# A graph kernel with an fp32 gather table built first, and table lookups with one-hots as TensorE's weights

**Profiler page.** One profiled execution on the slowest core, in us unless ns is written; L12 is line 12 of the kernel. 1 busy time (PEld: TensorE's weight loads), 2 busy tenths in 40 slices (PEclk: granted clock), 3 DMA queues, 4 the chain that ended last, 5 costly groups with the idle time before them and its releaser, 6 DMA issues.

```text
span 2663.0 us, 45897 instructions
## 1 busy us (share of the span) xinstructions
PE 1912.5 (72%) x13316; PEld 1590.2 (60%) x13316; DVE 1633.6 (61%) x5020; ACT 1275.7 (48%) x3986; POOL 1515.0 (57%) x1585
## 2 busy tenths in 40 slices
PE   4477778877877788887554342888889888888860
PEld 3355556655666566666443332777778777777760
DVE  5666666666676667787433452666665554555667
ACT  2566666665666666786332542455553222222223
POOL 0466666666666666665555666655655656556500
PEclk9699898899989998998765555577787877788895
DMA  4566656666433333334243433766676767677631
GB/s 117 161 161 150 168 149 168 150 161 163 112 108 108 109 107 107 108 106 129 81 133 85 102 97 99 200 190 193 184 196 182 200 185 192 189 201 208 178 125 49
DMA packets 367315, 386.87 MB, mean 145 GB/s; under 512 B 68070, under 2 KB 297107, under 8 KB 367057
## 3 DMA queue, kind: packets, MB, share of 16 engines
q1 hardware_dynamic: 297874, 250.76, 36.7%
q0 software_dynamic: 62720, 129.76, 16.2%
q10 hardware_dynamic: 6462, 3.34, 0.5%
HBM read 288.93 MB, written 91.97 MB: 143 GB/s over the span
## 4 chain that ended last, share of the span: by engine, by line
PE 36%; DVE 19%; another core or an unknown queue 15%; issue 14%; ACT 11%; DVEq 3%; SPq 1%; DMA 1%; ACTq 1%; POOL 0%; POOLq 0%
PE bank L1607 9%; PE bank L1001 5%; PE bank L1592 4%; PE bank L1584 3%; PE bank L1285 3%; DVEq L746 3%; PE bank L1294 2%; PE bank L1258 2%; DVE ring L1158 2%; PE bank L1298 2%; DVE ring L1168 2%; ACT ring L945 2%; PE bank L1594 1%; DVE ring L1173 1%
## 5 line engine op out<-in xcount | busy, mean ns | idle before, releaser
L928 POOL DMA_INDIRECT gtab<-ring,idx x784 | 759.9, 969 | 493.1 <-issue 225.6
L1046 POOL DMA_INDIRECT ra<-ptab,gis x784 | 746.5, 952 | 456.8 <-remote 222.7
L1001 PEld LDWEIGHTS bank<-ring 128*128 128x128 f32 x1568 | 285.4, 261 | 217.9 <-issue 187.6
L1001 PE MATMUL bank<-ring 128*128 128x78 f32 x1568 | 282.9, 342 | 174.4 <-issue 157.2
L1285 PE MATMUL bank<-wm,ring 128*128 128x128 f32 x1568 | 259.6, 298 | 72.1 <-issue 68.1
L1434 ACT ACTIVATE ring<-bank,attb 128x4 f32<-128x4 f32 x134 | 35.7, 267 | 548.1 <-remote 325.6
L1285 PEld LDWEIGHTS bank<-wm,ring 128*128 128x128 f32 x1568 | 235.1, 208 | 104.0 <-issue 93.0
L1607 PE MATMUL bank<-ring 128*128 128x130 f32 x1312 | 244.7, 337 | 66.8 <-issue 61.1
L1059 ACT ACTIVATE ring<-bank 128x512 f32<-128x512 f32 x196 | 116.4, 594 | 350.8 <-remote 332.6
L1298 PEld LDWEIGHTS bank<-identb,ra 128*128 128x128 bf16 x2352 | 160.4, 103 | 179.5 <-issue 179.0
L1607 PEld LDWEIGHTS bank<-ring 128*128 128x128 f32 x1312 | 209.8, 238 | 85.0 <-issue 78.0
(11 more groups left out here) (285 smaller groups left out, 3990.4 us busy)
## 6 DMA issues: line engine op xcount, KB each, us to landing
ring<-in_edge_attr SPq DMA_DIRECT2D x196, 256.0 KB
ring<-gtab SPq DMA_DIRECT2D x89, 393.0 KB
gtab<-ring SPq DMA_DIRECT2D x36, 687.8 KB
ra<-in_edge_weight SPq DMA_DIRECT2D x132, 128.0 KB
rt<-srcm SPq DMA_DIRECT2D x134, 125.0 KB
ring<-gtab SPq DMA_DIRECT2D x49, 327.5 KB
ring<-reld SPq DMA_DIRECT2D x196, 78.0 KB
ring<-gtab SPq DMA_DIRECT2D x49, 262.0 KB
```

Source lines behind the costliest of these rows:

```text
L928: G.indirect_dma_start(out=gtab[group_of(i)][:, :], out_offset=bass.IndirectOffsetOnAxis(ap=idx[:, n, i:i + 1], axis=0), in_=row[i % NE][: ...
L1001: k = T.matmul(bk[:, 256:256 + W], row[i % NE][:, n, 0:H], od2[i % NO2][:, n, :], start=(first and n == 0), stop=(n == 3), skip_group_chec ...
L1046: G.indirect_dma_start(out=gp[i % NGP][:, n, :], out_offset=None, in_=ptab[:, :], in_offset=bass.IndirectOffsetOnAxis(ap=gis[:, n, i:i + 1 ...
```

**Old kernel.**

| what | value |
|---|---|
| median of 3 runs | 2668.94 us (2664.21 to 2669.72) |
| the profiled execution | 2664.92 us, span 2663.0 us |
| busy over the span | TensorE 72%, VectorE 61%, ScalarE 48%, GpSimd 57% |
| 700 to 1000 us (edge stage): busy of 300 us | TensorE 240.2, VectorE 203.5, ScalarE 190.1, GpSimd 188.5; DMA 38% |
| 1330 to 1664 us (between the two): busy of 334 us | TensorE 130.1, VectorE 133.3, ScalarE 119.0, GpSimd 210.5 |
| 1900 to 2200 us (lookup stage): busy of 300 us | TensorE 257.7, VectorE 176.1, ScalarE 108.2, GpSimd 181.2; DMA 70% |
| chain of waits, share of the span | TensorE 36%, VectorE 19%, an unknown queue 15%, issue 14%, ScalarE 11% |

**Task.**

```python
# N = 6250 nodes, E = 100000 edges, 128 features, dst sorted
def gnn(x, src, dst, distances):
    radial = gaussians(distances)                              # 50 values per edge
    h = silu(concat([x[src], x[dst], radial]) @ Wm1 + bm1)     # Wm1: (128+128+50) x 128
    h = silu(h @ Wm2 + bm2)
    out = segment_sum(h @ Wm3 + bm3, dst, N)
    u = silu(concat([x, out]) @ Wu1 + bu1) @ Wu2 + bu2
    return silu(u @ Wi1 + bi1) @ Wi2 + bi2

def attention(x, src, dst, edge_attr):                         # edge_attr: 100000 x 128
    xt = logmap0(x)
    w = sigmoid(concat([xt[src], xt[dst], edge_attr]) @ att_w.T + att_b)
    s = xt + segment_sum(xt[src] * w, src, N) \
           + segment_mean(edge_attr, src, N) + segment_mean(edge_attr, dst, N)
    return proj(expmap0(s))

x = layernorm(x + gnn(x, src, dst, edge_weight))
x = layernorm(x + attention(x, src, dst, edge_attr_128))
```

**Change tried.** P becomes one fp32 table of 128 columns, its twelve matmuls per chunk become four fp32 ones, and the first bias moves from Q into the activation. The prologue builds P right behind the transposes, four blocks at a time, then Q; GpSimd's gathers wait for P and the indices alone, and have six buffers where they had four. In the lookup stage the one-hot becomes the weights (twelve bf16 matmuls of 128 columns where there were three of 512), so that the result has edges on partitions; VectorE masks it by four instructions and writes it beside the product of edge_attr and the attention weights; ScalarE sums both in one accumulation and applies the sigmoid. The broadcast load of the mask's row, the ten TensorE records per chunk that summed over partitions and moved the logit, and a wait of TensorE's result for the sigmoid go.

```diff
-NE, NGP, NOD, NST = 8, 4, 4, 8
+NE, NGP, NOD = 8, 6, 4
...
-        ptab, qtab = dr("ptab", [NP, 3 * H], bf16), dr("qtab", [NP, H])
+        ptab, qtab = dr("ptab", [NP, H]), dr("qtab", [NP, H])
...
         def prologue_pe(e):
...
+                q = t - 1
+                if q >= 0:
+                    e.wait_ge(s["pt5"], 16)
+                    e.wait_ge(s["xtc"], q + 1)
+                    e.wait_ge(s["pv"], q - 1)
+                    for j in range(min(4, NB - 4 * q)):
+                        b = 4 * q + j
+                        i = T.matmul(banks[(0, 7)[q % 2]][:, j * P:(j + 1) * P], xT[:, b * P:(b + 1) * P], wm1a[:, 0, :],
+                                     start=(j == 0), stop=True, skip_group_check=True)
+                    i.then_inc(s["pp"], 1)
...
+            for q in range(13):
+                e.wait_ge(s["qv"], q - 3)
+                for j in range(min(4, NB - 4 * q)):
+                    b = 4 * q + j
+                    i = T.matmul(banks[1 + q % 4][:, j * P:(j + 1) * P], xT[:, b * P:(b + 1) * P], wm1a[:, 1, :], start=(j == 0),
+                                 stop=True, skip_group_check=True)
+                i.then_inc(s["qp"], 1)
...
-            for q in range(25):
-                bk, nq = banks[1 + q % 4], min(2, NB - 2 * q)
-                e.wait_ge(s["p2a"], q - 3)
-                for j in range(nq):
-                    b = 2 * q + j
-                    T.matmul(bk[:, j * 256:(j + 1) * 256], xT[:, b * P:(b + 1) * P], wm1a[:, :, :], start=(j == 0),
-                             stop=False, skip_group_check=True)
-                    i = T.matmul(bk[:, j * 256 + 128:j * 256 + 256], onesb[:, :], bias3[:, 0, :], start=False, stop=True,
-                                 skip_group_check=True)
-                i.then_inc(s["pq"], 1)
...
         def rows_act(e, i):
...
-                    look(e, "lgt", i - 2)
                     for n in range(4):
-                        k = S.activation(prod[i % NPR][:, n, 0:H], prod[i % NPR][:, n, 0:H], ACT.Identity,
-                                         accum_out=lgs[i % 2][:, n:n + 1])
+                        k = S.activation(prl[i % NPR][:, n, :], prl[i % NPR][:, n, :], ACT.Identity, accum_out=lgs[i % 2][:, n:n + 1])
                     k.then_inc(lk["dot"], 1)
+                    look(e, "dot", i)
+                    S.activation(row[i % NE][:, :, H:H + 1], lgs[i % 2].rearrange("p (s o) -> p s o", o=1), ACT.Sigmoid,
+                                 bias=attb[:, :]).then_inc(s["lb"], 1)
...
         def rows_dve(e, r):
...
                 if i >= C1:
-                    k.then_inc(s["dm"], 1)
+                    bk = banks[(1, 2)[i % 2]][:, :].rearrange("p (s m) -> p s m", s=4)
+                    look(e, "prd", i)
+                    for n in range(4):
+                        V.scalar_tensor_tensor(out=v[:, n, H:H + NM], in0=iota[:, 0:NM], scalar=srcm[:, n, i:i + 1], in1=bk[:, n, 0:NM],
+                                               op0=ALU.is_equal, op1=ALU.mult)
+                    V.tensor_copy(v[:, :, H + NM:H + NM + 3], bk[:, :, NM:NM + 3]).then_inc(s["dm"], 1)
                     return
...
         def layer_pool(e):
-            settled(e)
+            e.wait_ge(s["tp"], 13 * 16)
+            e.wait_ge(s["r2"], 3)
+            e.wait_ge(s["b3"], 48)
+            e.wait_ge(s["rb"], 1)
+            e.wait_ge(s["c1"], 5)
+            e.wait_ge(s["r3"], 5)
...
-                    S.activation(h1[i % 2], banks[(1, 5)[i % 2]][:, :], ACT.Silu).then_inc(s["h1"], 1)
+                    S.activation(h1[i % 2], banks[(1, 5)[i % 2]][:, :], ACT.Silu, bias=bcol[:, 3:4]).then_inc(s["h1"], 1)
...
                     for n in range(4):
-                        for u in range(3):
-                            k = T.matmul(bk[:, n * P:(n + 1) * P], v[:, n, u * H:(u + 1) * H], identb[:, :], start=False,
-                                         stop=(u == 2), skip_group_check=True)
+                        k = T.matmul(bk[:, n * P:(n + 1) * P], v[:, n, :], ident, start=False, stop=True, skip_group_check=True)
                     k.then_inc(s["h1p"], 1)
...
             def look_load(i):
...
                                 (lkr[j][NQ:P, :], reld[i:i + 1, :].to_broadcast([W, ME])),
-                                (lkm[j][0:NM, :], srcm[i:i + 1, :].to_broadcast([NM, ME])),
                                 (tw[j][NQ:P, NM:NM + 3], bpar[bass.ds(window(SP, i), W), :])):
...
-                    V.scalar_tensor_tensor(out=lmk[i % NMK], in0=lkm[i % NLK], scalar=pcol, in1=banks[(1, 2)[i % 2]][:, :],
-                                           op0=ALU.is_equal, op1=ALU.mult).then_inc(lk["msk"], 1)
...
         def rest_pe(e):
...
-                    for j, w in enumerate((tw[i % NLK], tw2[:, 0, :], tw2[:, 1, :])):
-                        k = T.matmul(banks[(1, 2)[i % 2]][:, :], w, lkr[i % NLK], start=(j == 0), stop=(j == 2), skip_group_check=True)
+                    e.wait_ge(s["dm"], i - 1)
+                    for n in range(4):
+                        for j, w in enumerate((tw[i % NLK], tw2[:, 0, :], tw2[:, 1, :])):
+                            k = T.matmul(banks[(1, 2)[i % 2]][:, n * P:(n + 1) * P], lkr[i % NLK][:, n * P:(n + 1) * P], w,
+                                         start=(n == 0 and j == 0), stop=(j == 2), skip_group_check=True)
...
-                    for n in range(4):
-                        T.matmul(row_bank(i)[:, 384 + n:385 + n], lmk[i % NMK][:, n * P:(n + 1) * P], onec, start=False, stop=True,
-                                 skip_group_check=True)
-                    T.matmul(row_bank(i)[:, 384:388], ident, lgs[i % 2], start=False, stop=True, skip_group_check=True).then_inc(
-                        lk["lgt"], 1)
```

More of the change, by code:

```diff
@@ L250, in gnn_kernel @@
         b21 = sb("b21", [P, 1])
-        bcol = sb("bcol", [P, 3])
+        bcol = sb("bcol", [P, 4])
         vbc = sb("vbc", [P, H])
-        bias3 = sb("bias3", [P, 4, H], bf16)
+        bias3 = sb("bias3", [P, 3, H], bf16)
         bm2r = sb("bm2r", [P, 4, H], bf16)
@@ L283, in gnn_kernel @@
         bm3r = take(ra, [H])
-        relrow, qrow, mrow = [take(ra, [2, ME], bf16) for _ in range(3)]
-        mds0 = take(ra, [4, M])
+        ra.off = NB * (H + 2) + FREE
+        brow, bres, bpart = take(ra, [3, H])[0:1], take(ra, [2, 3 * H])[0:1], take(ra, [3, 3 * H], bf16)[0:1]
         mn, mx, bs = take(ra, [2]), take(ra, [2]), take(ra, [2])
         bsr = take(ra, [2, P])
-        lims, limok = take(ra, [2, M])[0:1], take(ra, [2, M])[0:1]
         ones1 = take(ra, [1])
[L290 to L293, removed]
+        assert ra.off <= NB * (H + 2) + FREE + NGP * 4 * H
+        ra.off = NB * (H + 2) + FREE + NGP * 4 * H
+        relrow, qrow = [take(ra, [2, ME], bf16) for _ in range(2)]
+        stp, stq = [[take(ring, [4, H]) for _ in range(13)] for _ in range(2)]
+        mds0 = take(ring, [4, M])
+        lims, limok = take(ring, [2, M])[0:1], take(ring, [2, M])[0:1]
         ring.off = 0
@@ L335, in prologue_sp @@
                 SP.dma_start(reld[m0:m0 + n, :], relrow[0:n, m0 // P, :]).then_inc(s["rd"], 16)
-            e.wait_ge(s["relrow"], 4)
+            for q in range(13):
+                nq = min(4, NB - 4 * q)
+                e.wait_ge(s["qv"], q + 1)
+                SP.dma_start(qtab[4 * q * P:(4 * q + nq) * P, :].rearrange("(i p) f -> p i f", p=P), stq[q][:, 0:nq, :]).then_inc(
+                    s["tq"], 16)
+            e.wait_ge(s["relrow"], 3)
             for n, m0 in SPANS:
                 SP.dma_start(srcq[m0:m0 + n, :], qrow[0:n, m0 // P, :]).then_inc(s["rd"], 16)
-                SP.dma_start(srcm[m0:m0 + n, :], mrow[0:n, m0 // P, :]).then_inc(s["rd"], 16)
@@ L351, in gnn_kernel @@
-        PT = [32 * ((25 - i + NST - 1) // NST) for i in range(NST)]
-        def tables_done(e):
[L354 to L362, removed]
+        LD, RI = 14 * 16, 3 * 16
+        PT = 16
+        def tables_done(e):
+            e.wait_ge(s["tp"], 13 * 16)
+            e.wait_ge(s["tq"], 13 * 16)
@@ L364, in prologue_act @@
         def prologue_act(e):
             S.dma_start(cst[:, :], A["consts"][:, 0:NCST]).then_inc(s["cst"], 16)
-            S.dma_start(lims.rearrange("o a m -> o (a m)"), A["consts"][0:1, NCST:NCST + 2 * M]).then_inc(s["lim"], 16)
[L367 to L371, removed]
+            for j in range(4):
+                S.dma_start(x_sb[:, 12 * j:12 * j + 12, :], A["x"][12 * j * P:(12 * j + 12) * P, :].rearrange(
+                    "(b p) f -> p b f", p=P)).then_inc(s[f"pt{j}"], 16)
@@ new lines, in prologue_act @@
+            e.wait_ge(s["zx"], 1)
+            S.dma_start(x_sb[0:N - FULL * P, FULL, :], A["x"][FULL * P:N, :]).then_inc(s["pt4"], 16)
+            S.dma_start(lims.rearrange("o a m -> o (a m)"), A["consts"][0:1, NCST:NCST + 2 * M]).then_inc(s["lim"], 16)
+            for t in range(14):
+                q = t
+                if q < 13:
+                    nq = min(4, NB - 4 * q)
+                    e.wait_ge(s["xt"], q + 1)
```

(80 more changed lines are left out.)

118 lines of the change are left out of this document (38 added, 80 removed).

**Predicted.** The prediction took TensorE to bound the lookup and edge stages, with GpSimd next in the lookup stage. Lookup -150, edge +45 and prologue -20 summed to -125 us, giving 2545 us, range 2440 to 2640.

**After the run.** Slower: a run takes 2.1% more time than it did.

The changed kernel takes 2725.1 us (median of 9 runs, 2703.62 to 2740.53) where the kernel before takes 2669.97 us in the same comparison: a ratio of 1.0209, 95% interval 1.0179 to 1.0239. It is slower, by 1.8 to 2.4%. The profiled execution took 2691.0 us (span 2689.2 us), the shortest of its runs, so the trace shows the smaller part of the loss: 26.2 us.

What follows compares the result with a forecast made beforehand.

Steps and rivals of the forecast that it cites:

- TensorE bounds the lookup stage and loses 1.77 us of work per tick: Lookup stage: TensorE, busy 258 of 300 us, sets the 6.42 us tick; its work falls 1.77 us to about 4.65.
- GpSimd then takes over at 5.0 us, and the tick becomes 5.3 us: -150 us: Lookup stage: four scatters with issue gaps need 5.0 us; a 5.3 us tick saves 1.1 us over 134 ticks, -150 us.
- the chain of the new reads: Lookup stage, experiments' second theory: one-hot reads lengthen the chain over TensorE, VectorE and ScalarE; tick above 6 us; no chance given.
- The edge stage pays +45 us: Edge stage: four fp32 matmuls replacing twelve bf16 cost +0.47 us a tick; buffers and smaller rows leave +0.23, +45 us.
- The prologue gives -20 us: Prologue: with P built first and no splitting into parts, the pipeline's first ticks come earlier, an estimated -20 us.
- The way to the slower side: Whole kernel: edge stage +92 us, lookup stage only -54 us, prologue 10 us, about 2697 us; chance of slower 0.10.

**Why the prediction was wrong.**

The prediction said 2545 us, faster; measured were 2725.1 us against 2669.97, a ratio of 1.0209. The main cause is in the lookup stage. The change makes a lookup tick's work on TensorE shorter than the four scatters that GpSimd issues for it, so that the scatters of one tick more often follow on those of the last without a gap (274 of 521 of them stand fifth or later in a run, 212 of 540 before), and in a run of back-to-back indirect DMAs, from about the fifth on, TensorE, ScalarE and SyncE are held up: TensorE stands still over 0.35 us at a time, with nothing to wait for, for 186.3 us of the stretch from 1664 to 2550 us where it did so for 47.4 us before. The change put into the kernel before without its new table and prologue costs as much (1.0232 of its time). With a stretch of 1.57 us free of DMAs put ahead of each chunk's four scatters, and nothing else touched, the held-up time is 0.4 us and the changed kernel takes 0.9866 of the kernel before instead of 1.0209. The same pause in the kernel before leaves it where it was, at 1.0016.

- *TensorE bounds the lookup stage and loses 1.77 us of work per tick.* That the work falls held, by a smaller size: TensorE's busy time per tick went from 257.7/46.75 = 5.51 us to 196.2/44 = 4.46 us, -1.05 us. That TensorE's work set the tick did not: with half of each chunk's scatters left out and TensorE's work as it was, the kernel before fell from 6.42 to 4.29 us a tick (TensorE's granted clock rose from 0.79 to 1.00 of full speed there). Over the whole stage TensorE's busy time went from 734.5 to 596.3 us, -138 us, and the hold-ups took that back, 186.3 - 47.4 = +139 us. On top of them TensorE stood idle for 37 us more, which makes the stage's +37.6 us; that part is not told apart. ScalarE, which is held up too, and GpSimd, which waits for it, may have part in it.
- *GpSimd then takes over at 5.0 us, and the tick becomes 5.3 us: -150 us.* This is the step that failed. 5.04 us is what GpSimd's four scatters need, 4 x 1.26 us, and it was taken as a bound that costs nothing to the others. But GpSimd's unbroken DMAs slowed the very engines that feed it: one tick took 4.1 us, the next one 9.1, and the mean was 6.82 us, over the 6.42 us of before. What GpSimd kept up here without holding the others up is four DMAs and a gap: with the 1.57 us gap the tick was 6.35 us, hardly less than 6.42 us (gaps between 0.94 and 1.57 us were not tried). The row that told of it stood in the profile before: "issue" was most of TensorE's idle time in this stage, 29.5 us of it ahead of one matmul line in 47 pieces of up to 1.1 us (below: which line waited, what ended the wait, us in total, times, longest), and the prediction took it for a sign that TensorE bounds the stage.

```profile
PE bank L1607 <- issue: 29.5, 47, 1.1
```

- *Is it the chain of the new reads instead?* No. With half of a chunk's scatters left out the changed kernel's tick fell to 4.00 us with the same chain. There VectorE, busy 292.8 of 300 us with the masks that the change gives it, is the next bound, and the kernel before with the same half took 4.29 us: what the change is worth with GpSimd out of the way is 0.29 us a tick, 37 us in the times of the whole kernel (2384.04 against 2421.13), not 150.
- *The edge stage pays +45 us.* It paid nothing: 1223.9 us before, 1216.2 after. Four fp32 matmuls took 1.26 us a tick and the twelve bf16 ones 1.10 us, +0.16 us where +0.47 was taken from another fp32 line, with longer records (298 against 280 ns) and more idle time ahead of them (0.29 against 0.13 us a tick); and the pace there was unchanged (198 against 199 gathers in 300 us).
- *The prologue gives -20 us.* It gave -5.4 us. The gathers start 38.7 us earlier, but behind 24 of them back to back the end of the prologue comes late: VectorE's copy of a matmul that is done at 70.7 us starts at 82.34 us, 1 us behind the last gather. This looks like the same hold-up, but it is seen in the trace alone; no run took it away.
- *The way to the slower side (about 2697 us: a full +92 us in the edge stage and a small gain in the lookup stage).* The time lay there, but not for that reason: the lookup part alone, put into the kernel before, took 1.0232 of its time.

Open is what it is in the chip that such a run occupies. The recorded end of a DMA is no guide to it: in the run of eight DMAs that starts at 1926.72 us the last record ends at 1936.87 us and TensorE's last late start comes at 1938.11 us, 1.24 us behind it. The Trainium skill says on the page "Perfetto Trace Analysis", section "DMA Instruction — SWDGE (GPSIMD)", that the profiler's end of such an instruction is where its last descriptor has been generated and not where the data have moved. The trace agrees: the packets of GpSimd's queue move until 1937.81 us, 0.94 us behind the record, and the last late start is 0.30 us behind them. No run here shows which of the two, descriptors or data, does the holding. Open is also why the same position in a run holds the kernel before up less (at the seventh DMA of a run one of TensorE, ScalarE and SyncE is held up for 0.35 of the time, in the changed kernel for 0.69); so the longer runs explain only part of the rise from 47.4 to 186.3 us.

**What to carry to other kernels.**

Before you count on GpSimd's indirect DMAs as the next bound at full pace, look at how many come back to back now, and at "issue" idle time on the other engines: if it sits in the second half of the runs, making the other engines faster can lengthen the runs and be paid back, as here. Here four scatters and then 1.57 us without any kept the others free, 0.94 us did not; fewer such DMAs (two a chunk, which left out half of the rows, took the tick from 6.8 to 4.0 us) were worth far more than less work on TensorE. An added pause on the engine that seems to bound is a cheap test for this.

**What the runs showed of the hardware.**

- From about the fifth of a run of indirect DMAs with 0.30 us between them, instructions of TensorE that wait on nothing started about 0.7 us or a multiple of it apart (1935.25, 1935.99, 1936.69, 1938.11 us), and ScalarE started its own next step 2.0 us late.
- A stretch of 1.57 us without such DMAs behind every four ended this (TensorE held up for 0.4 us where it was 186.3), one of 0.94 us did not (132.6 us).
- The amount of data moved did not bring it on: at 251 GB/s, with half of the scatters, TensorE was held up for 0.4 us, and at 163 GB/s, with all of them, for 186.3 us.
- With half of the scatters gone, TensorE's granted clock in 1900 to 2200 us was 0.98 and 1.00 where it had been 0.75 and 0.79, with TensorE busy for 251 and 291 us of 300 instead of 196 and 258; a mean record of the sums by dst took 276 ns instead of 314 in the changed kernel. With the 1.57 us gap, where the hold-ups were gone too and TensorE was busy for 200 and 253 us, the clock was 0.79 and 0.80.
